# Routed experts over gathered blocks of 128 rows in a two-layer fp32 kernel

**Profiler page.** How to read it: one execution, slowest core, us unless ns; L and a number is a source line. 1 busy time by engine, 2 the same in 40 slices (tenths; PEclk the granted TensorE clock), 3 DMA queues, 4 the chain that set the end, 5 groups by cost and what they waited for, 6 DMA issues and landing times.

```text
span 1200.2 us, 18978 instructions
## 1 busy us (share of the span) xinstructions
PE 1084.6 (90%) x7524; PEld 833.8 (69%) x7524; DVE 749.7 (62%) x1434; ACT 540.6 (45%) x874; POOL 353.9 (29%) x298
## 2 busy tenths in 40 slices
PE   5689999999999999696899899899998998999888
PEld 4365757676767676575678678687786886777766
DVE  4886666565656565546576676757756667566543
ACT  4353534444353535274354444544445444543333
POOL 1215150606060606033042221421423214223212
PEclk9899999999999999899799999999999999999979
DMA  4100101010001010301000101001000010000000
GB/s 141 63 19 2 36 2 35 2 36 2 36 1 36 2 36 2 102 22 32 35 1 1 36 1 36 0 1 36 1 17 20 1 35 1 1 18 1 18 1 18
DMA packets 9591, 26.55 MB, mean 22 GB/s; under 512 B 1184, under 2 KB 1568, under 8 KB 9504
## 3 DMA queue, kind: packets, MB, share of 16 engines
q1 hardware_dynamic: 9504, 25.34, 6.2%
HBM read 16.95 MB, written 8.39 MB: 21 GB/s over the span
## 4 chain that ended last, share of the span: by engine, by line
PE 76%; DVE 13%; ACT 6%; issue 3%; POOL 1%; DMA 0%; DVEq 0%; POOLq 0%; SPq 0%; ACTq 0%
PE psB L266 11%; PE psB L268 10%; PE psB L267 10%; PE psA L266 8%; PE psA L268 7%; PE psA L267 7%; PE psA L486 5%; PE accA L505 3%; DVE t L578 2%; PE psA L783 2%; PE accA L821 2%; PE psB L1074 2%; PE accA L510 2%; PE psA L344 2%; PE psA L776 1%
## 5 line engine op out<-in xcount | busy, mean ns | idle before, releaser
L266 PE MATMUL psB<-xh_b,mh 128*128 128x512 f32 x384 | 166.7, 434 | 22.2 <-DVE xl_b L371 21.8
L268 PE MATMUL psB<-xh_b,ml 128*128 128x512 f32 x384 | 157.9, 411 | 0.0
L267 PE MATMUL psB<-xl_b,mh 128*128 128x512 f32 x384 | 157.1, 409 | 0.0
L1218 POOL TENSOR_TENSOR hl<-hfull,hh 128x512 fp32r<-128x512 f32 x72 | 93.4, 1297 | 189.6 <-ACT hh L1099 189.6
L621 DVE TENSOR_TENSOR am<-psA,sm 128x1024 f32<-128x1024 f32 x64 | 76.7, 1218 | 63.0 <-PE psA L486 57.2
L266 PEld LDWEIGHTS psB<-xh_b,mh 128*128 128x128 f32 x384 | 76.3, 199 | 51.0 <-DVE xl_b L371 25.0
L733 POOL TENSOR_TENSOR hl<-hfull,hh 128x512 fp32r<-128x512 f32 x64 | 82.0, 1283 | 93.4 <-ACT hh L699 93.4
L1099 ACT ACTIVATE hh<-hfull 128x512 fp32r<-128x512 f32 x72 | 45.3, 629 | 130.4 <-DVE hfull L1204 92.0
L268 PEld LDWEIGHTS psB<-xh_b,ml 128*128 128x128 f32 x384 | 76.2, 198 | 18.2
L267 PEld LDWEIGHTS psB<-xl_b,mh 128*128 128x128 f32 x384 | 76.6, 200 | 14.8
L728 POOL TENSOR_TENSOR x<-x,sm 128x1024 f32<-128x1024 f32 x8 | 22.8, 2847 | 213.6 <-DVE xn_b L315 213.6
(11 more groups left out here) (262 smaller groups left out, 2847.3 us busy)
## 6 DMA issues: line engine op xcount, KB each, us to landing
x<-in_x SPq DMA_DIRECT2D x8, 512.0 KB, 3.5
between<-x SPq DMA_DIRECT2D x8, 512.0 KB, 2.6
x<-between SPq DMA_DIRECT2D x8, 512.0 KB, 4.1
out<-x SPq DMA_DIRECT2D x8, 512.0 KB, 2.9
hfull<-in_wm SPq DMA_DIRECT2D x6, 256.0 KB, 3.2
x<-in_wm SPq DMA_DIRECT2D x6, 256.0 KB, 3.1
ktok<-in_wm SPq DMA_DIRECT2D x4, 256.0 KB, 2.8
qp<-in_wm SPq DMA_DIRECT2D x3, 256.0 KB, 2.6
```

The costliest lines, as they stand in the source:

```text
L266: pe.matmul(psum, wh, xh, start=first, stop=False, skip_group_check=True)
L267: pe.matmul(psum, wh, xl, start=False, stop=False, skip_group_check=True)
L268: return pe.matmul(psum, wl, xh, start=False, stop=last, skip_group_check=True)
L1218: pool.tensor_tensor(hl[:, e % 2, :], hfull[:, e % 2, :], hh[:, e % 2, :], ALU.subtract)\
```

**Starting point.**

| | before |
|---|---|
| time, median of three runs | 1199.36 us |
| profiled execution: its own time | 1202.17 us |
| profiled execution: span | 1200.2 us |
| PE busy | 1084.6 us (90%) |
| PE weight loads | 833.8 us (69%) |
| DVE busy | 749.7 us (62%) |
| ACT busy | 540.6 us (45%) |
| POOL busy | 353.9 us (29%) |
| chain that ended last | PE 76%, DVE 13%, ACT 6%, issue 3% |
| DMA | 26.55 MB |
| granted TensorE clock, mean | 0.96 |

**Task.**

```python
logits = x @ router_weight.T
scores = sigmoid(logits)
scores_for_choice = scores + correction_bias
# two groups of four experts; the better group stays, the best two of it are chosen
topk_idx = top_k(where(mask > 0, scores_for_choice, 0.0), 2)
topk_w = scores at topk_idx, divided by their sum
comb = (one_hot(topk_idx, 8) * topk_w[..., None]).sum(1)
g = einsum('th,ehi->tei', x, w_gate)          # h = 256, i = 128
u = einsum('th,ehi->tei', x, w_up)
y = einsum('tei,eih->teh', silu(g) * u, w_down)
routed = einsum('teh,te->th', y, comb)
shared = silu(x @ sw_gate) * (x @ sw_up) @ sw_down
out = residual + routed + shared
```

**Modification.** The routed experts are computed for pairs of units (1024 tokens, 2048 chosen rows). Per unit, the router now also gives each token a slot in the region of each of its two experts (a running count per expert, summed over partitions with two matmuls), and eight indirect DMAs of GpSimd write the normalised rows into a buffer in HBM, sorted by expert. A small table in SBUF says for each of 23 blocks of 128 rows which expert and which rows it has; 23 covers every split of 2048 rows over eight experts. Per block the rows are loaded, transposed, multiplied by gate and up weights at a column offset read from the table into a register (rows stationary, 256 weight columns moving), activated, transposed again, multiplied by the down weights and stored to a second buffer. Two blocks make a step, so a pair has twelve steps. Then sixteen indirect DMAs per pair bring back the two result rows of each token, VectorE weights and adds them, and eight DMAs add them to the output in HBM, into which the shared expert's result has been stored. The blocks of a pair stand in the two rounds behind its last unit; of the last pair all twelve steps stand behind the last round, together with six of the pair before. Both buffers of both parities are cleared during layer 0 (9088 rows of 1 KB each, four buffers).

```diff
+SLOTS = 2 * UT
+NBLOCK = (2 * SLOTS + NE * (P - 1)) // P
+NSTEP = (NBLOCK + 1) // 2
+ROWS = (NE - 1) * SLOTS + (NBLOCK - SLOTS // P) * P
 USES = {
-    "moe": ["xT0", "xT1", "rt", "g0", "u0", "cT", "c0"] + [f"{n}{e}" for e in range(1, NE) for n in "guc"]
-           + ["g8", "u8"],
+    "moe": ["xT0", "xT1", "rt", "g", "u", "ps", "D0", "D1"],
+    "blk": ["X0", "G0", "X1"]
+           + [x for i in range(NSTEP - 2) for x in (f"H{i}", f"G{i + 1}", f"Y{i}", f"X{i + 2}")]
+           + [f"H{NSTEP - 2}", f"G{NSTEP - 1}", f"Y{NSTEP - 2}", f"H{NSTEP - 1}", f"Y{NSTEP - 1}"],
 }
-RING = {"l0": 2, "l1": 2, "ffn": 3, "moe": 3}
+RING = {"l0": 2, "l1": 2, "ffn": 3, "moe": 2, "blk": 3}
...
+            elif s[:-1] == "scat":
+                j = int(s[-1])
+                pool.wait_ge(S("moe_slot"), u + 1)
...
+                for k in range(2):
+                    index = slot[:, u // 2 % 3, u % 2, k, j:j + 1]
+                    pool.indirect_dma_start(rows_in[u // 2 % 2], bass.IndirectOffsetOnAxis(ap=index, axis=0),
+                                            moe_xn[j], None).then_inc(S("scat"), 16)
...
+        def blk_sp(sp, U, s):
...
+            for n, b in enumerate(step_blocks(i)):
+                v = sp.value_load(tab[0:1, q % 2, 1, b:b + 1], min_val=0, max_val=ROWS - P)
+                if s[0] == "L":
+                    sp.dma_start(blk_x[i % 2][:, n, :], rows_in[q % 2][bass.ds(v, P)]).then_inc(S(f"xld{i % 2}"), 16)
+                else:
+                    sp.dma_start(rows_out[q % 2][bass.ds(v, P)], blk_y[i % 2][:, n, :]).then_inc(S(f"yst{i % 2}"), 16)
...
+        def blk_pe(pe, U, s):
...
+            if s[0] == "X":
+                loaded(pe, q, i)
+                for n in range(len(blocks)):
+                    for k in range(KT):
+                        c = (k * 2 + n) * P
+                        last = pe.transpose(use.ps[:, c:c + P], blk_x[i % 2][:, n, k * P:(k + 1) * P], ident)
+            elif s[0] == "G":
+                Use("blk", q, f"X{i}").emptied(pe)
...
+                for n, b in enumerate(blocks):
+                    v = pe.value_load(tab[0:1, q % 2, 0, b:b + 1], min_val=0, max_val=(NE - 1) * EXPERT)
+                    for k in range(KT):
+                        c = W2["w0"] + k * GU
+                        last = mm3(pe, use.ps[:, n * GU:(n + 1) * GU], blk_xh[i % 2][:, k, n * P:(n + 1) * P],
+                                   blk_xl[i % 2][:, k, n * P:(n + 1) * P], mh[:, bass.ds(v + c, GU)],
+                                   ml[:, bass.ds(v + c, GU)], n == 0 and k == 0,
+                                   n == len(blocks) - 1 and k == KT - 1)
+            elif s[0] == "H":
+                Use("blk", q, f"G{i}").emptied(pe)
+                for n in range(len(blocks)):
+                    last = pe.transpose(use.ps[:, n * P:(n + 1) * P], blk_s[i % 2][:, n * P:(n + 1) * P], ident)
+            else:
+                Use("blk", q, f"H{i}").emptied(pe)
+                for n, b in enumerate(blocks):
+                    v = pe.value_load(tab[0:1, q % 2, 0, b:b + 1], min_val=0, max_val=(NE - 1) * EXPERT)
+                    c = W2["w0"] + KT * GU
+                    tok = slice(n * P, (n + 1) * P)
+                    last = mm3(pe, use.ps[:, n * D:(n + 1) * D], blk_hh[i % 2][:, tok], blk_hl[i % 2][:, tok],
+                               mh[:, bass.ds(v + c, D)], ml[:, bass.ds(v + c, D)], n == 0, n == len(blocks) - 1)
+            last.then_inc(S(use.full), 1)
...
+        def comb_pool(pool, U, s):
...
+                for k in range(2):
+                    index = slot[:, q % 3, u % 2, k, j:j + 1]
+                    pool.indirect_dma_start(pair_rows[i][:, k * D:(k + 1) * D], None, rows_out[q % 2],
+                                            bass.IndirectOffsetOnAxis(ap=index, axis=0)).then_inc(S(f"gat{i}"), 16)
+            else:
...
+                pool.dma_start(out[u, :, j, :], pair_rows[i][:, 0:D], accum_op=ALU.add).then_inc(S(f"add{i}"), 16)
...
+            "tail": {
+                "pe": "kG6 kY5 kX7 bxT kH6 kG7 brt bg kY6 kX8 kH7 kG8 bps kY7 kX9 kH8 kG9 kY8 kX10 bD kH9 kG10 "
+                      "kY9 kX11 kH10 kG11 kY10 kH11 KX0 kY11 KG0 KX1 KH0 KG1 KY0 KX2 KH1 KG2 KY1 KX3 KH2 KG3 KY2 "
+                      "KX4 KH3 KG4 KY3 KX5 KH4 KG5 KY4 KX6 KH5 KG6 KY5 KX7 KH6 KG7 KY6 KX8 KH7 KG8 KY7 KX9 KH8 "
+                      "KG9 KY8 KX10 KH9 KG10 KY9 KX11 KH10 KG11 KY10 KH11 KY11",
...
+            def clear(n):
+                a, b = ((0, 24), (24, 48), (48, ROWS // P))[n % 3]
...
+                for rows in (rows_in[n // 3], rows_out[n // 3]):
+                    to = rows.rearrange("(n p) d -> p n d", p=P)
+                    sp.dma_start(to[:, a:b, :], zero_rows[:, :].unsqueeze(1).to_broadcast([P, b - a, D]))\
+                      .then_inc(S("clear"), 16)
```

More of the change, by code:

```diff
@@ L67, in pieces2, with step_blocks, step_dmas @@
     return pieces(ROUTED_COLS) + [(ROUTED_COLS + a, n) for a, n in pieces(W2_COLS - ROUTED_COLS)]
+SLOTS = 2 * UT
+NBLOCK = (2 * SLOTS + NE * (P - 1)) // P
+NSTEP = (NBLOCK + 1) // 2
+ROWS = (NE - 1) * SLOTS + (NBLOCK - SLOTS // P) * P
+def step_blocks(i):
+    return [b for b in (2 * i, 2 * i + 1) if b < NBLOCK]
+def step_dmas(q, i):
+    same = [j for j in range(NSTEP) if j % 2 == i % 2]
+    return q * sum(len(step_blocks(j)) for j in same) + sum(len(step_blocks(j)) for j in same if j <= i)
 CHUNKS = [(hf, c) for hf in range(2) for c in range(NT)]
@@ L184, in build @@
         psC = [psA[:, 0, i, :] for i in range(2)]
-        accB = [psA[:, 1, i, :] for i in range(2)]
+        psF = [psA[:, 1, i, :] for i in range(2)]
         gk_ps = psB[:, 2, 0:KT * P]
@@ L191, in build @@
         stage_2 = [t1[:, 1, :], st0[:, :, :, :, :].rearrange("p b c f e -> p (b c f e)"), qp0[:, 1, :], ktok0[:, 1, :]]
+        blk_y = [hfull[:, s, :].rearrange("p (b d) -> p b d", d=D) for s in range(2)]
+        moe_xn = [xn_moe[:, j, :] for j in range(NT)]
+        moe_s = qp0[:, 1, :]
+        pair_rows = [ktok0[:, 1, :], flat(ln["b"]["xn"][:, :, :]),
+                     st0[:, :, :, :, :].rearrange("p b c f e -> p (b c f e)")[:, 0:2 * D]]
+        pair_rows += [am[:, c, :] for c in range(4)] + [w[:, c, :] for w in (gg, kf) for c in range(2)]
         def w2_at(name):
@@ L217, in __init__ @@
                 i = names.index(name)
-                before = NU * len(USES["ffn"]) // n if kind == "moe" else 0
+                before = NU * len(USES["ffn"]) // n if kind == "blk" else 0
                 self.n = before + u * (len(names) // n) + i // n
                 ahead = [x for x in names if x[0] == "x" and names.index(x) % n == i % n]
-                if n == 2 and ahead:
+                if kind in ("l0", "l1") and ahead:
                     if name[0] == "x":
@@ L671, in ffn_pe @@
                 last.then_inc(S(use.full), 1)
[L673 to L681, removed]
         def ffn_act(act, U, s):
@@ L1077, in moe_down @@
-        def moe_down(pe, U, e):
-            pe.wait_ge(S("moe_hl"), U[0] * (NE + 1) + e + 1)
-            down_pe(pe, "moe", U[0], e, NE + 1, *w2_at(f"wd{e}"), "moe_dn")
+            elif s == "g":
+                if u == 0:
+                    pe.wait_ge(S("w_lo"), M2_AT + M2_PIECES)
+                wh, wl, c = w2_at(f"w{NE}")
+                for n, name in enumerate("gu"):
+                    use = Use("moe", u, name)
+                    use.claim(pe)
+                    proj(pe, use.ps, "b", wh, wl, c + n * IE, GU, IE).then_inc(S(use.full), 1)
+            elif s == "ps":
+                use = Use("moe", u, "ps")
+                use.claim(pe)
+                pe.wait_ge(S("moe_pre"), u + 1)
+                pe.matmul(use.ps[:, 0:(NT + 1) * NE], col("one", 1).to_broadcast([P, P]), flat(pre[:, u % 2, :, :]),
+                          start=True, stop=False, skip_group_check=True)
+                pe.matmul(use.ps[:, 0:NT * NE], causal, flat(mt[:, :, :]), start=False, stop=True,
+                          skip_group_check=True).then_inc(S(use.full), 1)
+            elif s == "D":
+                pe.wait_ge(S("moe_hl"), u + 1)
+                wh, wl, c = w2_at(f"w{NE}")
+                c += KT * GU
+                for i in range(2):
+                    use = Use("moe", u, f"D{i}")
+                    use.claim(pe)
+                    for jj in range(2):
+                        tok = slice((2 * i + jj) * P, (2 * i + jj + 1) * P)
+                        last = mm3(pe, use.ps[:, jj * D:(jj + 1) * D], inner_h[:, tok], inner_l[:, tok],
+                                   wh[:, c:c + D], wl[:, c:c + D], jj == 0, jj == 1)
+                    last.then_inc(S(use.full), 1)
@@ L1091, in moe_act @@
                    .then_inc(S(use.free), 1)
[L1092 to L1112, removed]
@@ new lines, in build, with mark, need @@
+        ROUTE = (26, 27)
+        PLACE = (6, 7)
+        def route_dve(dve, u):
+            v4 = sc4[:, :, :].rearrange("p t (g e) -> p (t g) e", g=2)
+            scf = flat(sc[:, :, :])
```

(129 more changed lines are left out.)

413 lines of the change are left out of this document (256 added, 157 removed), and 47 rows, old and new, of the table ORDER.

**Forecast.** The prediction took TensorE (PE) to set the pace in the rounds and summed 578 us in front, 426 us for the rounds and 120 us behind them to 1124 us, with a range of 1065 to 1205 us.

**After the run.** The edit cost 2.1% of the run time.

The changed kernel takes 1225.35 us (median of four runs, 1218.84 to 1229.87) against 1199.95 us for the kernel before on the same chip. The ratio is 1.0208, with a 95% interval of 1.0161 to 1.0255: it is slower by about 25 us, clear of noise. The profiled execution took 1225.25 us, its span is 1223.5 us.

A forecast was written before the change was run, and what follows sets the result against it.

The forecast's parts named there:

- PE reads registers: In the rounds: TensorE's register reads, listed among the reasons for allowing 60 us, with no price of their own.
- the allowance for the rounds: 60 us added to the rounds' 366 us for attention waits, GpSimd's DMAs and adds, and register reads, giving 426 us.
- the sum behind the rounds: After the last round: 90 us for eighteen steps plus about 30 us for gathers, weighting and adds, 120 us.
- Where the change acts PE sets the pace.: In the seven rounds: TensorE, busy 523 of 549 us, was taken as the limit; VectorE was busy for 365.
- the 170 us of TensorE work saved: Routed experts: 139 us of TensorE work for 48 steps in place of 309 us.
- I allow 60 us: 426 us: The seven rounds: 549 less 270 plus 87 is 366 us, plus 60 us because TensorE won't stay as full.
- POOL issues up to 24 indirect DMAs ahead of attention passes.: In an even round: GpSimd's DMAs and eight adds precede attention passes, one reason for the 60 us allowed.
- A step takes about 5 us and not 2.9: 90 us.: Behind the rounds: eighteen steps run alone, each lengthened by three ScalarE and two VectorE passes between its products.
- the old 73 us: The time behind the rounds in the kernel before, as the prediction read it from the profile.
- The last gathers, weighting and adds come to about 30 us.: At the kernel's end, behind the eighteen steps: about 30 us more, making 120 us behind the rounds.
- The slower case that I named: Register reads and indirect DMAs cost some microseconds each; block rounds stay 78 us, later steps 8 us: about 1235 us; slower 0.13.
- 578 us in front: The part before the rounds: keeps its 578 us, with the clearing writes running beside it.

**Why the prediction was wrong.**

The main cause of the measured outcome is the reading of weight offsets into registers in TensorE's queue. With constant offsets in their place, and as many matmuls of the same sizes, the kernel took 1173.1 us against 1225.4 us with the reads and about 1200 us before the change: the reads cost 52 us, twice the loss. I had predicted 1124 us, a clear gain. The step of the prediction that failed is the one that gave these reads no price. Without them the change would have been a gain, and inside my range.

- **"PE reads registers" stood in the allowance for the rounds, without a price,** and not at all in the sum behind the rounds. Nothing in the trace of before had one. A read occupies TensorE's queue for 0.74 us in the median, from its start to the first weight load behind it, of which only 0.30 us is the load itself. A step (two blocks of 128 rows) has four of them, and two stood right behind the waits that end its critical chain. They cost 23 us in the rounds and 30 us behind them.
- **"Where the change acts PE sets the pace."** This premise failed too. I took TensorE's busy share of 95% in the rounds for a limit, and 4.83 us per expert as TensorE's time. The kernel before with two thirds of the routed matmuls left out took 1184.5 us, only 16 us less; its rounds took 76 us in place of 78, and an expert that stood alone kept its pace of 4.7 us, because a closed chain of VectorE's and ScalarE's passes takes just as long. TensorE was full because it had work for every wait, and the waits stayed when the work went; in the rounds the granted clock fell as well, from 0.97 to 0.87, and what part that had is not separated. So the 170 us of TensorE work saved were never 170 us of time. The rounds without blocks fell to 61.5 us, though the matmuls alone gave 2 us a round; what else went there are the experts' passes on the other engines. That the passes made the difference is concluded from this and was not run by itself.
- **"I allow 60 us: 426 us" for the rounds.** They took 470.5 us, and 447.9 us with constant offsets. The size was wrong by that much. The mechanism, that rounds without blocks are held by the attention's own waits, fits all that was seen but was not tested by cutting the attention: these two rounds take 61.5 us each with TensorE busy for 75% of them at a mean clock of 0.78, without the indirect DMAs they kept their length, and with a clock of 0.94 they still took 58 us. The other five take 347.6 us, and 324.5 us with constant offsets.
- **"POOL issues up to 24 indirect DMAs ahead of attention passes."** It does, and it hardly matters there: with scatters and gathers replaced by small memsets all seven rounds together lost 3 us.
- **"A step takes about 5 us and not 2.9: 90 us."** The mechanism was right: a step behind the rounds is a chain of passes. With constant offsets it settled at 4.83 us. With the reads it took 7.1 us. The 18 steps with what stands between them took 133 us, and 104 us with constant offsets. The other 14 us over my 90 are in the first six steps, among which the last unit's routing and shared expert stand; the sum counted nothing of the old 73 us for these. In the run with constant offsets one of these steps took 13.6 us.
- **"The last gathers, weighting and adds come to about 30 us."** 38.6 us, with sixteen gathers mostly 1.25 us apart. Without the gathers this end was 18 us shorter.
- **The slower case that I named,** register reads and indirect DMAs of some microseconds each with rounds staying at 78 us and steps of 8 us, named half of the cause and missed how it would look: the rounds did fall to 67 us in the mean, a read takes under 1 us as a rule, and steps took 7.1 us. Its 1235 us came close by luck: with 578 us in front and 30 us for the end, five rounds of 78 us and 18 steps of 8 us leave only 93 us for the two rounds without blocks, which took 123 us.

Put together: even without the reads the change brings 27 us and not 75. Thirty of the 48 steps go into rounds that take about 65 us without any read, and the other 18 and the final gather stand where nothing covers them: 142.5 us behind the rounds for 72.0 us before. That part of the loss is in the order of the work and remains whatever a read costs.

Moving the same number of reads ahead of the waits won back 27 of the 52 us (1198.6 us). The granted clock is why the last steps gained little from it: two steps at full clock took 5.5 and 5.7 us, while most of the last pair stayed at 6.8 us at a mean of 0.75, with the gate products at half the clock, 1.1 us longer than at the full one. The traces show the clock lower in stretches where TensorE waits and higher where it has more work: it went from 0.78 to 0.94 when matmuls were added to two half-idle rounds, which became 3.5 us shorter each. The Trainium skill (TensorE: Matmul & The Clock Gate, "What's actually happening") says that the throttled state is the default and that activity releases it; this case's traces agree. Which step gets which clock they don't settle: two of the changed kernel's last steps had the full clock and the ones before them, with the same work, a mean of 0.75.

So the 52 us are not 184 gaps added up. In steps at full clock the loss is all gap (2.5 us of a step). In the changed kernel's other last steps, at 0.50 to 0.77, slower matmuls cover part of the gaps and the step is as long, 6.3 to 7.7 us; with constant offsets both went, for the clock was 1.00 in the settled steps. Over the whole kernel the split between gap and clock stays open.

**What to carry to other kernels.**

An engine that is busy for 95% of a stretch is shown to be its limit only when its work is cut and the time falls with it; look for a stretch where the same work stands alone, and see what ends each wait there. When work is made sparse, price three things before the matmuls saved: reads of registers in the queue of the engine that computes (put them ahead of the waits, not behind), the steps that end up with nothing beside them, and the clock that an emptier TensorE gets. Dense work that is spread evenly below another chain can be nearly free.

**What the runs showed of the hardware that was not expected.**

- A read of one word of SBUF into a register of TensorE's queue shows 0.30 us for the load, 0.15 us for the arithmetic behind it and 0.02 us for the bound, and in the median 0.74 us from its start to the first weight load behind it. At full clock 0.43 to 0.56 us of each read between two groups of matmuls was seen as a longer distance between starts, so the queue had run ahead of the array by only a few tenths of a microsecond; where the read stood behind a wait it was 1.06 us.
- Where TensorE was granted half the clock, the gap of a read between two blocks' gate products shrank to 0.1 us or nothing: a step with reads took as long at 0.75 (6.8 to 7.4 us) as at 1.00 (6.9 and 7.2 us).
- An indirect DMA of 128 rows of 1 KB holds GpSimd for about 1 us (0.94 to 1.05 us in most) and the next one starts mostly 1.25 us after it; issued beside other work they cost the rounds almost nothing, 3 us in all seven.
- More matmuls made a stretch shorter: 54 matmuls of 512 columns added to a round of 61.5 us gave one of 58 us, with the mean granted clock at 0.94 in place of 0.78.
